# Dense attention as one unrolled stream of steps over the batches, with two shared PSUM slots and an uneven share of maxima per step

### What does this kernel compute?

```python
scores = jnp.einsum('bhqd,bhkd->bhqk', q, k) / math.sqrt(dh)
attn = jax.nn.softmax(scores, axis=-1)
ctx = jnp.einsum('bhqk,bhkd->bhqd', attn, v)
dense_output = ctx @ out_proj_w.T + out_proj_b
Q = src @ Qp_w.T + Qp_b; K = src @ Kp_w.T + Kp_b; V = src @ Vp_w.T + Vp_b
aw = jax.nn.softmax(jnp.einsum('bqr,bkr->bqk', Q, K) / math.sqrt(R), axis=-1)
topv, topi = jax.lax.top_k(aw, kk)
sparse_attn = jnp.zeros_like(aw).at[bi, si, topi].set(topv)
sparse_attn = sparse_attn / (jnp.sum(sparse_attn, axis=-1, keepdims=True) + 1e-09)
sparse_output = jnp.einsum('bqk,bkd->bqd', sparse_attn, V)
fused = sig * dense_output + (1.0 - sig) * sparse_output
```

### Which lines change?

Each engine now runs one list of jobs, sorted by a time given in steps and unrolled over all four batches. The jobs of a batch (projections, parts, sparse scores, counts, selection, products, output) stand between the steps of this and the neighbouring batches. Twelve kinds of PSUM job and the maxima share two slots of two banks, taken in turn in the order of the list, each with one count of fills and one of empties. The maxima are handed out over 32 steps, from nine steps ahead of the batch's first, 1 to 7 in a step. GpSimd takes the subtractions of the split; of the five counts that move the threshold ScalarE and VectorE do half of the rows each, and VectorE the last count; the division by the sum of the weights moves behind the sparse product, which is now made with queries on the partitions and added in PSUM with an identity. V is kept for two batches, and the buffers of parts and turned weights no longer lie in that of the exponentials.

```diff
+TILES = (7, 7, 6, 7, 3, 7, 3, 7, 4, 5, 5, 3, 5, 2, 4, 6, 2, 4, 3, 2, 3, 3, 1, 3, 4, 1, 1, 1, 1, 4, 7, 7)
+STEPS = {
+    "project": (-22.4, -21.39),
...
+    "store_parts": (-17.87, -16.11),
+    "sparse_project": (-9.67, -9.17),
+    "load_heads": (-9.55, -5.84, 0.35, 3.79),
+    "sparse": (-8.67, -7.67, -6.67, -4.67, -4.55, -3.67, -1.92, -1.67),
...
+    "rank": (19.17,),
+    "good": (20.17,),
+    "select": (20.58, 21.24, 22.28, 22.38, 24.44, 25.2, 26.48, 28.51),
+    "turn_weights": (21.21, 21.58, 22.59, 24.84, 25.08, 27.21, 27.33, 29.33),
+    "sparse_out": (22.43, 23.55, 24.55, 25.55, 26.55, 27.55, 28.55, 30.55),
...
+    "turn_out": (9.03, 17.83, 25.12, 34.29),
+    "turn_ctx": (34.96,),
+    "out": (38.04,),
+def max_times():
+    return [c - MAX_LEAD + (j + 0.75) / TILES[c] - 0.06 for c in range(NSTEP) for j in range(TILES[c])]
+def stage_order():
+    steps = []
+    for n in range(B * NSTEP):
+        steps += [(n + e / 8, "exp", n, e) for e in range(2 * GH)]
+        steps += [(n + 1.15 + 0.25 * c, "weigh", n, c) for c in range(2)]
+    times = max_times()
+    for b in range(B):
+        n0 = b * NSTEP
+        steps += [(n0 + times[k], "max", b, k) for k in range(NMAX)]
...
+            early = 9 if b == 0 and name in ("sparse", "sparse_project") else 0
+            at = PLACES.get(name, [(i,) for i in range(len(when))] if name not in SINGLE else [()])
+            steps += [(n0 - early + t, name, b) + a for t, a in zip(when, at)]
+    return [step[1:] for step in sorted(steps, key=lambda step: step[0])]
...
+        for job in order:
+            if job[0] in SLOT_JOBS:
+                place[job] = (len(place) % 2, len(place) // 2 + 1)
+        def slot(*job):
+            return banks(2 + 2 * place[job][0])
...
+                def await_place(*job):
+                    s, count = place[job]
+                    if count >= 2:
+                        pe.wait_ge(emptied[s], count - 1)
...
-                        act.activation(d[:, i], scores, ACT.Exp, bias=nsmax[:, i:i + 1], accum_out=Z[:, i:i + 1]).then_inc(w_a, 1)
-                        act.activation(junk_a[:, 0], scores, ACT.Identity, bias=nsmax[:, i:i + 1], accum_out=s1[:, i:i + 1]).then_inc(w_a, 1)
+                        act.activation(sc[:, i % 2], slot(*job), ACT.Identity, bias=nsmax[:, i:i + 1], accum_out=s1[:, i:i + 1]).then_inc(empties(*job), 1)
+                        act.activation(d[:, i], sc[:, i % 2], ACT.Exp, accum_out=Z[:, b % 2, i:i + 1]).then_inc(w_a, 1)
...
-                    for i in range(NBLK):
-                        dve.tensor_scalar(d[:, i], d[:, i], rz[:, i:i + 1], None, ALU.mult).then_inc(A_v, 1)
+                        pool.tensor_tensor(so[:], so[:], rz[:].unsqueeze(2).to_broadcast([P, NBLK, P]), ALU.mult).then_inc(so_p, 1)
...
+                for step in order:
+                    task(*step)
```

More of the change, by code:

```diff
@@ L1222 @@
 DAMP = (1.0, 0.6, 0.4, 0.4, 0.3)
[L1223 to L1228, removed]
+NMV = len(DAMP)
+HB = NBLK // 2
+NMOVE = 6
 NPICK = 11
 BQ, BK, BSQ, BSK, BO, LAM, NPAR3 = 0, 1, 2, 3, 4, 5, 6
+MAX_LEAD = 9
+SLOT_JOBS = ("project", "sparse_project", "dense_v", "sparse_v", "sparse", "max", "turn_max", "good",
+             "turn_weights", "sparse_out", "turn_out", "turn_ctx", "out")
+SINGLE = ("dense_v", "aim", "rank", "good", "bad", "sparse_v", "inverse_sum", "scale_sparse", "turn_ctx", "out", "store_out")
@@ new lines @@
+MAX_TURN = (1.18, 2.12, 1.7, 0.28)
+PLACES = {"count": [(j, t) for j in range(NMV) for t in range(HB)], "tile": [(i, part) for i in range(NBLK) for part in range(3)]}
+def max_times():
[9 more added lines that the diff above has]
+        steps += [(n0 + times[k], "max", b, k) for k in range(NMAX)]
+        steps += [(n0 + times[32 * g + 31] + MAX_TURN[g], "turn_max", b, g) for g in range(NG)]
+        for name, when in STEPS.items():
+            early = 9 if b == 0 and name in ("sparse", "sparse_project") else 0
+            at = PLACES.get(name, [(i,) for i in range(len(when))] if name not in SINGLE else [()])
+            steps += [(n0 - early + t, name, b) + a for t, a in zip(when, at)]
+    return [step[1:] for step in sorted(steps, key=lambda step: step[0])]
@@ L1273, in dense_attention_stage @@
         craw = sb("craw", [P, T])
-        part = PT[:, 0, 0:3].rearrange("p a t -> p (a t)").bitcast(BF16).rearrange("p (i a t) -> p i a t", i=2, a=3)
+        ctxT = craw
+        shared = sb("shared", [P, 3, T])
+        part = shared[:].rearrange("p a t -> p (a t)").bitcast(BF16).rearrange("p (i a t) -> p i a t", i=2, a=3)
+        AT, junk_a = shared[:, 0:2], shared[:, 0:2]
+        f, Vs = shared[:, 2], shared[:, 2]
         below = (Qs, Ks)
-        AT = PT[:, 1, 0:2]
-        Z, E, rz = (sb(n, [P, NBLK]) for n in ("Z", "E", "rz"))
+        Z = sb("Z", [P, 2, NBLK])
+        E, rz = (sb(n, [P, NBLK]) for n in ("E", "rz"))
         rden = sb("rden", [P, NBLK, GH])
         cn = sb("cn", [P, NBLK, P])
-        ctxT = craw
-        f = PT[:, 0, 3]
+        so = sb("so", [P, NBLK, P])
         ps = ctx.enter_context(nc.psum_tensor("d_ps", [P, 8, HALF], F32))
@@ L1306, in dense_attention_stage, with await_filled, await_emptied, fills @@
         NST, NPO = 4, 6
+        NWA = 2
         PAIRS = [(h4, i) for h4 in range(GH) for i in range(NBLK)]
[L1308 to L1323, removed]
+        order = stage_order()
+        place = {}
+        for job in order:
[3 more added lines that the diff above has]
+            return banks(2 + 2 * place[job][0])
+        def await_filled(engine, *job):
+            s, count = place[job]
+            engine.wait_ge(filled[s], count)
+        def await_emptied(engine, *job):
+            s, count = place[job]
+            engine.wait_ge(emptied[s], count)
+        def fills(*job):
+            return filled[place[job][0]]
+        def empties(*job):
+            return emptied[place[job][0]]
         nc.disable_value_cache = True
@@ L1335, in _, with task @@
                 sp.wait_ge(rows_p, 2)
[L1337 to L1340, removed]
+                def task(name, b, *at):
+                    if name == "store_parts":
+                        i, = at
+                        sp.wait_ge(part_a, 4 * b + 3 + i)
+                        sp.wait_ge(split_p, 4 * b + 3 + i)
+                        if b >= 1 and i == 0:
+                            for g in range(NG):
+                                sp.wait_ge(stacked[g], 16 * NST * b)
                         for a in range(3):
                             sp.dma_start(dq[i, a].rearrange("e h t -> h e t"), part[:, i, a]).then_inc(parts_out, 16)
[L1344 to L1348, removed]
+                    elif name == "load_heads":
+                        g, = at
+                        sp.wait_ge(parts_out, 16 * NPO * (b + 1))
+                        if b >= 1:
+                            sp.wait_ge(st_mm, 2 * GH * (NSTEP * (b - 1) + NBLK * (g + 1)))
+                            sp.wait_ge(max_v, NMAX * (b - 1) + GH * NBLK * (g + 1))
+                            sp.wait_ge(stacked[g], 16 * NST * b)
                         heads = slice(GH * g, GH * g + GH)
@@ L1387, in _ @@
+                for step in order:
+                    task(*step)
             @block.tensor
             def _(pe):
-                for count in (st_mm, ct_mm, spo_mm, good_mm):
-                    pe.sem_inc(count, START)
                 pe.wait_ge(loaded, 16 * NLD)
-                pe.wait_ge(made, 5 + RANKS)
-                def project(i, bank):
-                    for c in range(2):
-                        mm = pe.matmul(ps[:, bank + c], wqk[:, i], xs[:, c * HALF:(c + 1) * HALF], start=True, stop=True)
-                    mm.then_inc(proj_mm, 1)
@@ L1400, in _ @@
[L1400 to L1427, removed]
@@ new lines, in _, with whole @@
+                pe.wait_ge(made, 4 + RANKS)
+                pe.wait_ge(made_v, 3)
+                def await_place(*job):
+                    s, count = place[job]
+                    if count >= 2:
+                        pe.wait_ge(emptied[s], count - 1)
+                def whole(job, lhsT, rhs, rows=P):
+                    for c in range(2):
+                        mm = pe.matmul(slot(*job)[0:rows, c * HALF:(c + 1) * HALF], lhsT, rhs(slice(c * HALF, (c + 1) * HALF)), start=True, stop=True)
+                    mm.then_inc(fills(*job), 1)
@@ new lines, in turned, with x_of, task @@
+                def turned(job, blocks):
+                    for i in range(NBLK):
+                        mm = pe.transpose(slot(*job)[:, i * P:(i + 1) * P], blocks(i), ident[:])
+                    mm.then_inc(fills(*job), 1)
+                def x_of(b, lo, n):
+                    return xT[:, b * T + lo:b * T + lo + n]
+                def task(name, b, *at):
+                    job = (name, b) + at
+                    if name in SLOT_JOBS:
+                        await_place(*job)
+                    if name in ("project", "sparse_project"):
+                        i, = at
```

(213 more changed lines are left out.)

585 lines of the change are left out of this document (232 added, 353 removed).

### Where does the old version spend its time?

The page is one execution under the profiler, slowest core; times in us unless marked ns, Lnnn a source line. Parts: engine busy times, 40 slices in busy tenths (PEclk is TensorE's granted clock), DMA queues, the critical chain, the costliest instruction groups (busy, mean ns, idle before and its releaser), DMA issues. The chain is left out here.

```text
span 3327.1 us, 39243 instructions
## 1 busy us (share of the span) xinstructions
PE 2673.2 (80%) x11792; PEld 1109.6 (33%) x11792; DVE 2320.8 (70%) x3158; ACT 1791.8 (54%) x3130; POOL 748.2 (22%) x501
## 2 busy tenths in 40 slices
PE   6677766679998979998858887888788878887786
PEld 2222222246665346655321223222322232222332
DVE  6998799766665366665349784878497858785244
ACT  5333623346665446665436674667466746675353
POOL 3676267643332033331020000000000000000111
PEclk8778778889999989999977999799979997999898
DMA  2231223200000000000010001000100010000100
GB/s 92 76 107 64 73 77 100 81 10 1 1 1 28 0 7 1 1 1 1 0 49 35 2 1 63 22 2 1 58 27 2 2 53 32 2 2 20 45 13 13
DMA packets 29730, 97.05 MB, mean 29 GB/s; under 512 B 5684, under 2 KB 6816, under 8 KB 26912
## 3 DMA queue, kind: packets, MB, share of 16 engines
q1 hardware_dynamic: 28944, 92.38, 8.1%
q10 hardware_dynamic: 576, 2.10, 0.2%
HBM read 81.49 MB, written 12.98 MB: 28 GB/s over the span
## 5 line engine op out<-in xcount | busy, mean ns | idle before, releaser
L1627 ACT ACTIVATE d_PT<-d_ps 128x512 f32<-128x512 f32 x1024 | 562.5, 595 | 296.4 <-PE d_ps L1463 291.8
L1691 DVE TENSOR_REDUCE d_mx<-d_ps 128x1 f32<-128x1024 f32 x512 | 599.7, 1219 | 126.4 <-PE d_ps L1442 125.9
L1442 PE MATMUL d_ps<-d_KS,d_QS 96*128 96x512 bf16 x1024 | 354.6, 435 | 78.7 <-DVE d_mx L1691 54.3
L1463 PE MATMUL d_ps<-d_QS,d_KS 128*128 128x512 bf16 x1024 | 358.5, 394 | 56.0 <-ACT d_PT L1627 43.6
L222 PE MATMUL m_ps<-m_hC,m_ident 128*128 128x512 f32 x512 | 316.8, 755 | 104.2 <-POOL m_hC L216 94.3
L414 ACT ACTIVATE m_ps<-m_dt,m_neg_a 128x512 f32<-128x512 f32 x256 | 176.5, 691 | 324.3 <-DVE m_hs L568 211.7
L1982 POOL MEMSET f_mean_w<- 128x128 f32 x1 | 0.2, 209 | 1371.9 <-POOLq L1326 1371.9
L1472 PE MATMUL d_ps<-d_PT,d_Vd 128*32 128x512 f32 x2048 | 279.6, 620 | 11.6 <-ACT d_craw L1622 8.9
L216 POOL TENSOR_TENSOR m_hC<-m_hs,m_Cs 128x1024 f32<-128x1024 f32 x86 | 211.0, 2460 | 195.7 <-DVE m_hs L568 184.5
L781 POOL TENSOR_TENSOR l_t<-l_t 128x512 f32<-128x512 f32 x128 | 162.3, 1268 | 411.4 <-DVE l_t L1102 411.4
L814 PE MATMUL l_ps<-l_wqk,l_hT 128*128 128x512 f32 x256 | 148.3, 663 | 93.0 <-DVE l_hT L1086 84.6
(11 more groups left out here) (315 smaller groups left out, 4762.9 us busy)
## 6 DMA issues: line engine op xcount, KB each, us to landing
m_Cs<-m_scratch_c SPq DMA_DIRECT2D x64, 512.0 KB, 3.8
m_xpad<-m_scratch_b SPq DMA_DIRECT2D x32, 512.0 KB, 4.9
d_KS<-d_scratch_qk SPq DMA_DIRECT2D x16, 576.0 KB
d_QS<-d_scratch_qk SPq DMA_DIRECT2D x48, 192.0 KB
d_scratch_qk<-d_PT SPq DMA_DIRECT2D x30, 256.0 KB, 3.0
xT<-in_xT SPq DMA_DIRECT2D x4, 512.0 KB, 3.6
l_tab<-in_l_tables SPq DMA_DIRECT2D x2, 1024.0 KB, 4.8
summed<-d_PT ACTq DMA_DIRECT2D x4, 512.0 KB, 8.2
```

The costliest lines, as they stand in the source:

```text
L1442: mm = pe.matmul(ps[:, 2 + 2 * (k % 2) + c], QS[0:KQ, h, i * P:(i + 1) * P], KS[0:KQ, h, c * HALF:(c + 1) * HALF], start=True, stop=True)
L1463: pe.matmul(ps[:, e % 2], KS[:, h, kb * P:(kb + 1) * P], QS[:, h, c * HALF:(c + 1) * HALF], start=True, stop=True).then_inc(st_mm, 1)
L1627: act.activation(PT[:, n % 2, h4, c * HALF:(c + 1) * HALF], ps[:, e % 2], ACT.Exp).then_inc(exp_a, 1)
L1691: dve.tensor_reduce(mx[:, k:k + 1], banks(2 + 2 * (k % 2)), AX_X, ALU.max).then_inc(max_v, 1)
```

### What were the times without the change?

| | us |
|---|---|
| median of 3 runs (lowest, highest) | 3331.02 (3327.53, 3331.38) |
| the profiled execution, its span | 3328.86, 3327.1 |
| busy: TensorE, VectorE, ScalarE, GpSimd | 2673.2, 2320.8, 1791.8, 748.2 |
| first and last start of an exponential (L1627) | 1796.9, 3032.7 |

### What happened to the run time?

Run time went down by 5.5%.

The kernel took 3143.82 us, median of 4 runs (3142.49 to 3145.94), beside 3329.28 us before: ratio 0.9445, 95% interval [0.9429, 0.9462], 185 us less. The profiled execution took 3143.46 us, its span is 3141.7 us.

What follows compares the result with a forecast made beforehand. It took TensorE's 8.2 us a step to bound the dense stage: 1050 us of steps, 115 start and 25 tail make 1190 us, 204 less than 1394; hence 3125 us, range 3055 to 3205, faster with 0.9.

Steps and rivals of the forecast that it cites:

- the three gaps between batches: Dense stage: stretches without exponentials, 98 us each, 294 us in all, to be laid under the neighbouring steps.
- Start and tail: Dense stage ahead of first exponential: 51 tiles instead of 38, 115 us; behind the last, without the sparse product: 25 us.
- VectorE's total: VectorE's busy time in the dense stage: about 8 us less a batch, 990 us in all.
- TensorE's term: Dense stage: TensorE keeps about 1055 us of busy time for the steps, 8.2 us each, part of it waiting.
- 128 equal steps of 8.2 us, set by TensorE: Dense stage between start and tail: 128 equal steps at 8.2 us each, 1050 us.
- The feared way: Two PSUM slots in strict turn: one held-up job stops maxima and exponentials; 10 us steps give 3354 us; slower 0.08.
- a mere thinning of the maxima: Dense steps: each gets fewer maxima, 128 over 32 steps, where five were taken per step until they ran out.

### Why was the prediction right, and which step of it missed?

**The main cause was named rightly.** The prediction was 3125 us (3055 to 3205), measured were 3143.8 us. It said that the work of the three gaps between batches would lie under the neighbouring steps. It does, and this is the main cause of the gain. A batch has 32 steps of 8 exponentials with their weighting matmuls; from step 21 of a batch to the next batch's first exponential the kernel took some 179.3 us before and takes some 134.3 us, three times, which is 135 of the 185 us. Steps 0 to 20 give 53 us over the four batches, with fewer maxima in them (63 a batch instead of 90); a longer start (10 us), a longer end of the last batch (23 us) and a shorter tail (30 us) nearly cancel. With the batches moved apart in the list, and slots, hand-out of the maxima, unrolling and moved work kept, the time is 3325.7 us, the time of before within 0.2%. There steps 0 to 20 are 55 us shorter than before too, but the stretches up to the next batch 51 us longer: the overlap of the batches is needed for the whole gain.

**Start and tail were about right.** Forecast were 115 us ahead of the first exponential and 25 us behind the last; 109 and 28.4 us were measured (98.9 and 58.8 before).

**VectorE's total came out, its working did not.** VectorE was to be busy 990 us in the dense stage, 8 us a batch less than before; it is 986.1. But what the forecast named adds up to some 5 us a batch by the trace of before: less 5.4 us for scaling the weights and four subtractions of 1.22 us, plus four counts of 1.28 us. The stage lost 35 us, 8.8 us a batch; where the rest comes from was not traced, so that this total came near is in part luck.

**TensorE's term was too large.** TensorE was to keep 1055 us of its busy time for the steps; it has 974 (1067.3 less 80.0 and 13.5 in start and tail). Some 20 of the 81 us lie in the working, as the trace of before leaves about 1034 us (1130.2 less 61.3 and 35.2). The rest fits that its busy time is no fixed work: the same bf16 matmul of 512 columns took 634 ns (median) in a stretch with the granted clock at 0.50 (1.2 GHz) and 379 ns in one at 1.00 (2.4 GHz). In the gaps of before the mean granted clock was 0.81 to 0.84, in batch 1's steps now it is 1.00, and the stage's mean went from 0.90 to 0.96. How much of the 185 us the clock gives back was not tried by itself. The Trainium skill, "TensorE: Matmul & The Clock Gate", section "Part 1: The HAM clock gate", says that the array stands at half rate by default and that activity releases it. The rows agree: in the gap of the batches moved apart the clock stood at 0.50 for 34 us, behind 8 us in which TensorE was busy 2.6. The Trainium skill also warns, in "Perfetto Trace Analysis", section "Identifying the Most-Contended Engine", that matmul busy time is a bad measure of how near TensorE is to its peak. The rows agree: TensorE's busy time in the stage fell from 1130.2 to 1067.3 us with as many matmuls of scores and of weighting as before.

**The step that missed is "128 equal steps of 8.2 us, set by TensorE".** Their mean came out at 8.36 us (1070.5 us in 128 steps), but as a mean of two unlike kinds. Steps 0 to 20 take 6.9 us and are nearly full on two engines at once: in batch 1 VectorE is busy 140.5 of 145.2 us, TensorE 133.9. Maxima over half of the keys left them at 144.1 us, bf16 weights at 144.3, both together at 131.0; in total the two gave 48 and 12 us alone, and 125 us together. Steps 21 to 31, which hold the next batch's sparse scores and 65 of the 128 maxima beside this batch's turned weights, take 12.2 us each, with TensorE busy 90%, VectorE 78% and ScalarE 65%. There the short maxima gave 6.5 us, bf16 1.6 and both 12.7, so TensorE's work alone is not the pace there either; what is stays open. That the 8.2 us came so near is in part luck. TensorE's work is 7.6 us a step and not 8.2, and with the maxima dealt evenly over the steps, as equal steps would have them, the kernel took 3238.7 us, outside the stated range.

**The feared way came true in part.** A job that holds a shared slot was to stop the maxima and the exponentials, at 10 us a step. In steps 21 to 31 of batch 1 that is seen: ScalarE waits 16.1 us for VectorE before it reads the sparse scores out of their slot, TensorE 6 us for those slots, and the exponentials 19.9 us for TensorE. But these 134.3 us replace 179.3 us in which the gap stood, so they still gain. How much the two slots in strict turn cost there was not tried by itself.

**The uneven hand-out was undervalued.** The forecast took it as a mere thinning of the maxima. With four to each step the kernel took 3238.7 us: 95 of the 185 us hang on it. A maximum costs 1.6 us in steps 0 to 20, where VectorE and TensorE have little time left, and some 0.3 us in steps 21 to 31, where VectorE is idle for 30 of 134 us. About half of the price is VectorE's time: with maxima over half of the keys the even hand-out cost 51 us. The other half stays open. "Perfetto Trace Analysis" in the Trainium skill, section "Optimization Strategy", says that a kernel whose most-contended engine changes over time can gain from interleaving those regimes. The runs agree, and add that what is interleaved has to be handed out by the room that each stretch leaves.

### What carries over to other kernels?

Where stretches with idle engines repeat between full ones, lay the next round's work under the present one, and place it by each stretch's free time on every engine, not evenly. Count busy time by stretch: a mean of 8.4 us hid steps of 6.9 and of 12.2 us. When cutting one engine's work moves nothing, cut two at once before blaming the waits: here 48 and 12 us alone became 125 us together. When the size of an overlap's gain is estimated from busy time, take TensorE's as an upper bound where its clock was low.

### What was not expected of the hardware?

A maximum over 512 columns took 691 ns of VectorE and one over 1024 took 1218 ns. If the time grows evenly with the columns, some 164 ns (twice 691 less 1218, an estimate) do not depend on them.

The weighting matmuls went from two records each in f32 (592 ns at their shortest) to one in bf16 (378 ns). That took 19 us of TensorE's busy time from batch 1's steps 0 to 20 and less than 1 us from their length, with the granted clock at 0.96 instead of 1.00: it fell in steps in which TensorE was busy 79%.
